# Products of zeros on the whole array ahead of the first real ones, and a new order of calls

## The edit

`warm` takes its zeros from `bonus_v`, which VectorE clears first of all, in place of `attn`, which GpSimd clears after the conv tiles. Its products have 128 rows, 128 columns of weights and 256 columns of data, in place of 96, 96 and 192, and there are 24 of them in place of 12. The lists of calls of all engines are new. The core of the diff, with the opening of each list:

```diff
-WARM = 12
+WARM = 24
...
             def warm(*units):
-                pe.wait_ge(S["padded"], 1)
+                pe.wait_ge(S["blank"], 2)
                 for u in units:
-                    mm(qk_bank[0][0:C, 0:2 * C], attn[:, 0, :], attn[:, :, :].rearrange("c p o -> c (p o)"), start=True, stop=True).then_inc(S["warmed"], 1)
+                    mm(qk_bank[0][:, 0:256], bonus_v[0][:, 0:128], bonus_v[1][:, 0:256], start=True, stop=True).then_inc(S["warmed"], 1)
...
             def constants():
+                for tile in bonus_v:
+                    v.memset(tile[:, :], 0.0).then_inc(S["blank"], 1)
...
# TensorE
-            warm(*range(6))
-            tap_weights(0, 1)
+            warm(*range(12))
+            tap_weights(*range(4))
+            warm(*range(12, 18))
+            group_deviation(0)
             group_mean(0)
-            group_deviation(0)
             group_variance(0)
-            warm(6, 7)
-            tap_weights(2, 3)
+            warm(*range(18, 24))
+            tap_weights(4)
             value_bias(0)
-            tap_weights(4)
-            warm(8)
-            qk_1x1(0)
-            warm(9)
-            qk_1x1(*range(1, 7))
-            warm(10, 11)
-            qk_1x1(7)
+            qk_1x1(*range(6))
+            out_weights()
+            qk_1x1(6, 7)
             value_1x1(0, *range(5))
-            conv(0, 0)
-            value_1x1(0, 5, 6)
-            conv(0, *range(1, 5))
-            out_weights()
-            conv(0, 5, 6)
-            gram(0, 0, 1)
+            conv(0, *range(4))
+            value_1x1(0, 5)
+            gram(0, 0)
+            conv(0, *range(4, 8))
...
# ScalarE
             qk_1x1(*range(5))
             qk_first_tap(0)
             qk_1x1(5, 6, 7)
-            value_1x1(0, *range(4))
             qk_first_tap(1)
-            copy_qk(0, 0)
-            value_1x1(0, 4, 5, 6)
+            value_1x1(0, 0, 1)
+            copy_qk(0, 0, 1)
+            normalize(0, 1)
...
# VectorE
             group_spread(0)
+            out_gain()
+            conv_weights(0, 1)
+            value_weights(0)
+            qk_weights()
             group_shift(0)
-            conv_weights(0)
-            value_weights(0)
-            conv_weights(1, 2)
-            qk_weights()
-            conv_weights(3, 4)
+            conv_weights(2, 3, 4)
             normalize(0, 0)
             qk_conv(0, 0)
-            out_gain()
-            qk_conv(0, 1)
-            statistics(1, 0, 1, 2)
...
# GpSimd
             zero_borders(0, 1)
-            clear_pad()
             zero_borders(1, 0)
             add_taps(0, 0, 0)
+            clear_pad()
+            add_taps(0, 1, 0)
             zero_borders(1, 1)
...
```

More of the change, by code:

```diff
@@ L832, in _ @@
+            gram(0, 7, 8)
+            turn(0, 19)
+            value_1x1(1, 1)
+            turn(0, 20, 21, 22)
+            gram(0, 9)
+            turn(0, 23)
+            value_bias(1)
+            turn(0, 24, 25)
+            gram(0, 10)
+            value_1x1(1, 2)
+            gram(0, 11, 12)
+            turn(0, 26, 27, 28)
+            value_1x1(1, 3)
+            turn(0, 29, 30, 31)
+            gram(0, 13, 14, 15)
+            value_1x1(1, *range(4, 8))
+            conv(1, 0, 1)
             cosines(0)
-            value_1x1(1, 6)
+            conv(1, 2, 3)
@@ L851, in _ @@
-            gram(1, 1, 2)
-            kvr_bias(0)
+            value_mean(0)
+            project(0, *range(4))
+            conv(1, 5)
+            group_mean2(0)
+            project(0, *range(4, 8))
+            group_variance2(0, 0)
+            conv(1, 6)
+            group_variance2(0, 1, 2)
+            gram(1, 0)
+            group_variance2(0, 3, 4)
+            conv(1, 7, 8)
+            keys(0, 0)
             values(0, 0)
-            keys(0, 0)
-            gram(1, 3)
-            receptances(0, 0, 1)
+            gram(1, 1)
@@ L857, in _ @@
             values(0, 1)
             keys(0, 1)
-            conv(1, 10, 11)
+            conv(1, 9)
+            gram(1, 2, 3)
             keys(0, 2)
             values(0, 2)
-            conv(1, 12, 13)
-            receptances(0, 2, 3, 4)
+            kvr_bias(0)
+            conv(1, 10)
             keys(0, 3)
-            receptances(0, 5, 6, 7)
+            conv(1, 11, 12)
+            receptances(0, 0, 1)
             values(0, 3)
+            gram(1, 4)
+            receptances(0, *range(2, 7))
@@ L867, in _ @@
             keys(0, 4)
-            conv(1, 14, 15)
+            receptances(0, 7)
+            conv(1, 13)
+            gram(1, 5)
+            conv(1, 14, 15, 16)
+            keys(0, 5)
             values(0, 4)
-            gram(1, 4)
+            conv(1, 17, 18)
+            gram(1, 6)
             values(0, 5)
-            gram(1, 5)
+            keys(0, 6)
+            gram(1, 7, 8)
+            conv(1, 19, 20)
+            keys(0, 7)
             values(0, 6)
-            keys(0, 5)
-            conv(1, 16, 17)
+            conv(1, 21, 22)
@@ L876, in _ @@
             values(0, 7)
[L877 to L883, removed]
             gram(1, 9)
-            conv(1, 22)
             keys(0, 8)
-            conv(1, 23, 24, 25)
+            conv(1, *range(23, 27))
             values(0, 8)
-            gram(1, 10, 11)
             keys(0, 9)
-            conv(1, 26, 27)
+            conv(1, 27)
+            gram(1, *range(10, 14))
@@ L902, in _ @@
             variance(0, 0)
+            cosines(1)
+            values(0, 11)
             centered(0, 1)
-            cosines(1)
+            output(0, 0)
             variance(0, 1)
-            output(0, 0)
-            values(0, 11)
+            projection_weights(1)
             centered(0, 2)
-            projection_weights(1)
-            output(0, 1)
+            project(1, 0, 1)
+            variance(0, 2)
             value_mean(1)
-            project(1, 0)
-            variance(0, 2)
-            project(1, 1, 2)
+            project(1, 2)
             centered(0, 3)
             project(1, 3)
+            output(0, 1)
             variance(0, 3)
             group_mean2(1)
-            project(1, 4, 5)
+            project(1, 4)
             centered(0, 4)
+            project(1, 5)
+            variance(0, 4)
+            group_variance2(1, 0, 1)
             project(1, 6, 7)
-            variance(0, 4)
+            centered(0, 5)
             output(0, 2)
-            group_variance2(1, 0, 1)
-            centered(0, 5)
-            output(0, 3)
             group_variance2(1, 2, 3, 4)
@@ L930, in _ @@
             keys(1, 0)
+            values(1, 0)
+            keys(1, 1)
+            rise_of(1, 0)
+            values(1, 1)
+            output(0, 3)
+            rise_of(1, 1)
             centered(0, 6)
-            values(1, 0)
-            rise_of(1, 0)
+            values(1, 2)
             variance(0, 6)
[L935 to L938, removed]
             keys(1, 2)
-            values(1, 2)
-            centered(0, 7)
+            values(1, 3)
@@ L942, in _ @@
             keys(1, 3)
             rise_of(1, 2)
+            centered(0, 7)
+            values(1, 4)
+            rise_of(1, 3)
+            keys(1, 4)
+            output(0, 4)
             variance(0, 7)
-            values(1, 3)
             numerator(1, 0)
-            keys(1, 4)
-            rise_of(1, 3)
+            rise_of(1, 4)
+            receptances(1, 0, 1)
             numerator(1, 1)
-            receptances(1, 0)
             keys(1, 5)
-            rise_of(1, 4)
-            receptances(1, *range(1, 8))
@@ L954, in _ @@
-            values(1, 4)
+            receptances(1, *range(2, 8))
             numerator(1, 2)
-            output(0, 5)
             rise_of(1, 5)
             numerator(1, 3)
-            output(0, 6)
-            keys(1, 6)
+            keys(1, 6, 7)
+            output(0, 5)
             values(1, 5)
-            keys(1, 7)
-            values(1, 6)
             rise_of(1, 6)
             numerator(1, 4)
-            values(1, 7)
+            values(1, 6)
             rise_of(1, 7)
             numerator(1, 5)
-            keys(1, 8, 9)
@@ L970, in _ @@
-            values(1, 8, 9)
+            keys(1, 8)
+            values(1, 7, 8)
             rise_of(1, 8)
+            keys(1, 9)
+            output(0, 6)
+            values(1, 9)
             numerator(1, 6)
-            values(1, 10)
             rise_of(1, 9)
+            numerator(1, 7)
             keys(1, 10)
-            numerator(1, 7)
+            output(0, 7)
             keys(1, 11)
             numerator(1, 8)
-            values(1, 11)
+            values(1, 10)
             rise_of(1, 10, 11)
@@ L981, in _ @@
             numerator(1, 9)
-            output(0, 7)
+            values(1, 11)
+            centered(1, 0)
             numerator(1, 10)
-            centered(1, 0, 1)
+            output(1, 0, 1)
+            centered(1, 1)
             variance(1, 0, 1)
-            output(1, 0, 1)
             numerator(1, 11)
@@ L989, in _ @@
             variance(1, 2)
```

(319 more changed lines are left out.)

155 lines of the change are left out of this document (54 added, 101 removed).

## What the kernel has to compute

```python
x = x + _L0_conv_ref(_gn(x), ...)   # x: (16, 96, 64, 64) f32, _gn: group norm, 32 groups of 3 channels
x = x + _L1_conv_ref(_gn(x), ...)

# L0: 1x1 convolution to q, k, v; depthwise 3x3; attention between channels, 4 heads; 1x1 projection
qkv = einsum('bchw,oc->bohw', x, w_qkv)
qkv = conv3x3_depthwise(qkv, w_dw)
q, k = l2norm(q), l2norm(k)                        # over the 4096 pixels
attn = softmax(einsum('bhcn,bhdn->bhcd', q, k) * temperature)
out = w_proj @ (attn @ v)

# L1: k, v, r by 1x1; a numerically stable RWKV recurrence over the tokens, both ways
no = maximum(o, u + kt); A = exp(o - no); Bw = exp(u + kt - no)
y = (A * p + Bw * vt) / (A * q + Bw)
h = sigmoid(r) * 0.5 * (x_fwd + x_bwd)
out = Wo @ layernorm(h)
```

## Where the time went without the edit

| | |
|---|---|
| measured, median of 3 | 386.46 us (386.14 to 389.46) |
| the profiled execution's own time | 386.03 us |
| its span, slowest core | 384.2 us (cores 376.2 to 384.2) |
| TensorE products / weight loads busy | 355.6 us (93%) / 215.0 us (56%) |
| VectorE busy | 328.9 us (86%) |
| ScalarE busy | 238.7 us (62%) |
| GpSimd busy | 35.6 us (9%) |
| mean granted TensorE clock, cores | 0.964 to 0.984 |

### Profiler output for the unedited kernel

The page is one execution under the profiler, slowest core; times in us unless marked ns, Lnnn a source line. Parts: engine busy times, 40 slices in busy tenths (PEclk is TensorE's granted clock), DMA queues, the critical chain, the costliest instruction groups (busy, mean ns, idle before and its releaser), DMA issues. The chain is left out here.

```text
span 384.2 us, 5114 instructions; the slowest of 8 cores (376.2 to 384.2 us)
## 1 busy us (share of the span) xinstructions
PE 355.6 (93%) x1714; PEld 215.0 (56%) x1714; DVE 328.9 (86%) x456; ACT 238.7 (62%) x396; POOL 35.6 (9%) x81
## 2 busy tenths in 40 slices
PE   2999999999999999899999998999999988858994
PEld 2744699988897866456788774343323322212331
DVE  3243999999979998999989999849799799999984
ACT  1005383343577439788796584719699896866573
POOL 9120022000010000000020000000100000000031
PEclk9999999999999999999999998559999999998998
DMA  7993002407413470008140210102600110111255
GB/s 192 244 236 87 3 0 46 114 0 113 135 26 59 68 179 2 0 2 259 64 72 15 61 27 7 21 2 28 158 14 0 20 20 3 41 26 43 35 68 98
DMA packets 8770, 24.84 MB, mean 65 GB/s; under 512 B 2212, under 2 KB 2436, under 8 KB 8168
## 3 DMA queue, kind: packets, MB, share of 16 engines
q1 hardware_dynamic: 6720, 18.59, 18.8%
q0 software_dynamic: 2016, 5.90, 11.2%
q10 hardware_dynamic: 8, 0.02, 0.0%
HBM read 13.43 MB, written 5.90 MB: 50 GB/s over the span
## 5 line engine op out<-in xcount | busy, mean ns | idle before, releaser
L585 PE MATMUL bank<-w_qk,conv_a 128*128 128x192 f32 x288 | 56.1, 330 | 0.0
L585 PE MATMUL bank<-w_qk,conv_b 128*128 128x192 f32 x288 | 54.6, 326 | 0.0
L585 PEld LDWEIGHTS bank<-w_qk,conv_a 128*128 128x128 f32 x288 | 47.2, 189 | 9.7 <-issue 9.7
L585 PEld LDWEIGHTS bank<-w_qk,conv_b 128*128 128x128 f32 x288 | 48.1, 190 | 0.0
L1097 ACT ACTIVATE qk_sb<-bank 128x384 f32<-128x384 f32 x32 | 15.3, 483 | 36.7 <-PE bank L585 21.0
L1444 DVE SCALAR_TENSOR_TENSOR v_conv<-kv_space,vec,v_conv 96x2048 f32<-96x2048 f32 x14 | 32.8, 2341 | 2.1 <-ACT v_conv L1075 2.0
L1549 DVE TENSOR_TENSOR_SCAN top<-derived,top,bank 128x512 f32<-128x512 f32 x24 | 30.7, 1278 | 3.3 <-PE bank L679 1.5
L1599 DVE TENSOR_TENSOR_SCAN num<-keep_space,num,gain_space 128x512 f32<-128x512 f32 x24 | 30.7, 1281 | 2.9 <-PE bank L734 2.2
L1444 DVE SCALAR_TENSOR_TENSOR v_conv<-mix_space,vec,v_conv 96x2048 f32<-96x2048 f32 x14 | 32.8, 2345 | 0.2
L1575 DVE TENSOR_TENSOR_SCAN den<-keep_space,den,gain_space 128x512 f32<-128x512 f32 x24 | 30.7, 1277 | 2.7 <-ACT gain_space L1176 2.3
L598 PEld LDWEIGHTS bank<-qk_sb 128*96 128x96 f32 x256 | 24.3, 164 | 7.7 <-issue 5.2
(11 more groups left out here) (200 smaller groups left out, 666.3 us busy)
## 6 DMA issues: line engine op xcount, KB each, us to landing
xy<-x_dram SPq DMA_DIRECT2D x8, 384.0 KB, 9.5
out_dram<-v_conv POOLq DMA_DIRECT2D x14, 192.0 KB, 3.8
conv_c<-x_dram SPq DMA_DIRECT2D x12, 128.0 KB, 4.6
v_conv<-ring_space POOLq DMA_DIRECT2D x2, 768.0 KB, 8.6
out_dram<-xy SPq DMA_DIRECT2D x1, 1536.0 KB, 9.2
conv_a<-x_dram SPq DMA_DIRECT2D x8, 144.0 KB, 5.4
conv_b<-x_dram SPq DMA_DIRECT2D x8, 144.0 KB, 4.0
out_dram<-xy SPq DMA_DIRECT2D x1, 1152.0 KB, 6.3
```

Source lines behind the costliest of these rows:

```text
L585: ins = mm(acc, rows, weight, start=(b == 0), stop=(b == 6))
```

## On the chip

The kernel now needs 3.6% less time.

The kernel after takes 372.18 us (median of 4, 371.76 to 372.96) against 386.39 us (median of 4, with one run more than in the table above): a ratio of 0.9636, 95% interval 0.9616 to 0.9657, or 14.2 us less. The span of its slowest core is 369.9 us, and its cores lie within 367.7 to 369.9 us, where those of before ran from 376.2 to 384.2 us.

The account below looks back on a forecast made before the run. VectorE's start was taken to wait on TensorE's slow q and k 1x1 products; starting 8 us earlier gives 386.5 - 8 = 378.5, the new order about 1 us, the low-clock stretch possibly taking part back: 378 us, range 372 to 385.

Parts of the forecast that it names:

- what bounds the start: VectorE's tap chain, begun at 35.15 us, idles 8.82 us for q and k 1x1 products at 866 ns a record.
- the whole start reaches the end: VectorE is 97% busy from 60 to 100 us, so nearly all of the 8 us earlier start shortens the kernel.
- the start: First taps on VectorE begin at about 27 us, 8 us earlier.
- the shift of the norm: In the opening, the shift at 18.63 us comes 1 to 2 us earlier, its small products being first and quicker.
- from the first 1x1 product to the chain: The 1x1 products between 24.45 and 36.50 us halve, down to ScalarE's pace, saving 4 to 6 us.
- why these zeros and not the old ones: At TensorE's start, zeros on all 128 rows and columns from about 2 us should bring the higher pace; 96 x 96 didn't.
- The rival named for a slower time: Zeros don't raise the pace: 24 cost 22 us in TensorE's queue, start about 6 us later, 392 us; slower, chance 0.10.
- the new order of the later calls: The new order of calls was taken as worth about 1 us.
- the long stretch at the lower clock near 240 us: From 250 to 260 us, granted clock 0.60, VectorE busy 4.96 of 10 us: can stay or grow, taking part back.

## Looking back

### Why the prediction was right, and which steps were off

**The main cause.** The kernel became faster because TensorE's first real products run at the higher pace, held through the opening by products of zeros that stand between its thin products, those of four rows or of one column. VectorE's chain of taps therefore starts at 26.05 to 27.4 us in place of 35.15 to 35.6 us. With the new zeros and TensorE's opening alone changed, and every other call in its old place, the kernel took 376.08 us, ratio 0.9737, 10.3 of the 14.2 us; with the same zeros in the old order of calls it took as long as before, ratio 0.9995; with the new order and the old zeros the chain started at 34.6 us and the kernel took 384.1 us.

**Right: what bounds the start.** The forecast said that VectorE waits 8.82 us for 1x1 products that run at the lower pace, and that they would halve. The wait is 1.02 us now on the slowest core and 0.91 to 2.87 us on the others, and six records of 512 columns take 2.84 us, 473 ns each, against 866 ns. (What the forecast calls eight products are eight records, that is four products; the ratio is the same.)

**Right: the whole start reaches the end.** The forecast passed 8 us of earlier start on in full, because VectorE is busy 97% of the following stretch. On two cores without a long stretch at the lower clock the span was 376.2 us before and 367.4 us with the new zeros and TensorE's opening alone, 8.8 us less, for starts at 35.16 and 26.29 us, 8.9 us apart.

**Off in size: the time.** It was put at 378 us, range 372 to 385, a gain of 8 us from the start and 1 us from the later order. Measured are 372.18 us, at the lower end of that range, with 9.1 us from the start and some 4 to 5 us from what comes later. The forecast didn't work out the second part at all, so that its time came this near is in part luck.

**Off in its parts: the start.** It was put at about 27 us and came at 26.05 us on the slowest core. Two of its terms fit there: the shift of the norm 1.1 us earlier (forecast 1 to 2 us), and from the first 1x1 product to the chain 5.85 us in place of 10.70 us, 4.85 us less (forecast 4 to 6 us). Together these make 5 to 8 us, and the forecast took the upper end. The term that was left out is what lies between the shift and the first 1x1 product: 2.64 us in place of 5.82 us, 3.2 us less. In the kernel before TensorE had zeros, products of four rows and products of one column to do there, all at the lower pace; now part of them stands ahead of the shift, and the rest runs at the higher pace. The reason given for the shift, that its small products come first, doesn't hold either: in the new order more zeros and more products of four rows stand ahead of them. With the old zeros in this order the shift came at 22.16 us, 3.5 us later than before; only the higher pace pays for it. By core the shift ranged from 17.56 to 18.89 us, between 1.1 us earlier and 0.25 us later, because four cores lost the pace for about 3.5 us before the moment products.

**Wrong: why these zeros and not the old ones.** The forecast took the whole array for what raises the pace. With 24 products of 96 rows and columns from 2 us on, the first 24 records took 8.80 us, 367 ns each, so these rose too. Whether they rose where the old zeros did not because they start earlier, run for longer or have 256 columns is open. What the whole array does is to keep the pace or bring it back in time: the small ones lost it on all eight cores before 20 us, six of them for at least 6 us, and the kernel took 379.06 us. Where the zeros stand matters as much: with all 24 ahead of everything the clock was at 0.50 on every core behind the thin products, and the kernel took 379.27 us. The forecast had no term for losing the pace again, and that is also the real danger in the change: the new zeros in the old order lost it on all cores and gained nothing. The rival named for a slower time, zeros that don't raise the pace at all, didn't occur.

**Mis-sized: the new order of the later calls.** It was put at 1 us; between the kernel with the new zeros and TensorE's opening alone (376.08 us) and the whole change (372.18 us) lie 3.9 us. Between the fastest cores of the two there is nothing: 367.4 us against 367.7 us. The difference is the long stretch at the lower clock near 240 us, which the forecast said could stay or grow. In the kernel before it left VectorE 3.9 us less work within 30 us (from 225 to 255 us 25.21 us busy at a mean clock of 0.71 on core 2, 29.11 us at 1.00 on core 4), and 5.3 us less within the 40 us up to 265 us; those two spans are 384.2 and 376.2 us. In the profiled execution of the kernel after no core stays low for more than about 7 us there, and its cores are within 2.2 us of each other.

**What keeps that stretch short.** The traces tie it to the new order, whatever the zeros and the start. From 220 to 270 us the mean granted clock was 0.93 or more on all 40 cores of the five profiled kernels with the new order, whose chains start anywhere from 24.9 to 34.6 us. In the three with the old order of the later calls it was 0.80 to 0.90 on 9 of 24 cores. The other runs agree: in the four of the kernel after no core had a mean clock under 0.973 over the whole run, while in the four with TensorE's opening alone changed that its ratio rests on 11 of 32 were under 0.967. The rows from 220 to 270 us of the kernel before (core 2), of the one with TensorE's opening alone changed (core 7) and of the kernel after (core 3, one of its lowest):

```profile
220.00:270.00 50.00, 47.82 (x182) 24.28 (x180) 42.46 (x78) 31.97 (x61) 2.38 (x3) 0.80 0.11 18
220.00:270.00 50.00, 48.02 (x164) 19.84 (x162) 40.38 (x76) 30.33 (x60) 3.17 (x4) 0.80 0.22 45
220.00:270.00 50.00, 46.63 (x195) 16.86 (x194) 44.75 (x82) 38.30 (x75) 3.17 (x4) 0.93 0.22 44
```

Which of the moved calls does it is open. Nor does the order rule out such a stretch elsewhere: with the old zeros in the new order one core of eight had a mean clock of 0.56 from 315 to 330 us and VectorE busy 8.43 of 15 us, against 14.18 us on another core at 1.00, with spans of 382.0 and 375.7 us.

### What to carry to other kernels

Where thin products (few rows, or a single column) come before the first wide ones, put products of zeros between them, without idle time, up to the first wide one. In this kernel it was there that the pace was lost, and an early rise that was lost again was worth nothing (ratio 0.9995). When the first heavy products of a kernel take twice as long a record as the same shapes later, look for what waits on them: here a faster opening of TensorE moved VectorE's start by 9 us, and the whole kernel by about as much. Compare the cores one by one, since the metric is the slowest of them: with 12 zeros in place of 24, a marginal opening, the cores of one execution lay 8.8 us apart. Look past the opening too, since the kernel before had 8.0 us between its cores from a stretch at the lower clock near 240 us.

### What the runs showed of the hardware

- In the kernel before the granted clock reads 1.00 through an opening in which 512-column records take 866 ns, about twice the 446 ns of later. Only after a first rise does the column show the low state, as 0.50. Until then the pace must be read from the durations of records.
- A TensorE that counts as busy all the time can lose the higher pace. With zeros on 96 rows and columns it was busy 2.00 of 2 us in each window from 10 to 20 us on one core, and the clock averaged 0.79 from 18 to 20 us and 0.50 from 20 to 26 us. The Trainium skill, "TensorE: Matmul & The Clock Gate", section "HAM oscillation — how this bites in real kernels", ties the fall to waits between groups of matmuls. The new zeros in the old order of calls, with 2.90 us idle and a mean clock of 0.54 from 12 to 18 us, agree; the busy windows of the small zeros show a fall without such a wait.
- The same program falls or holds by the core: with 12 zeros in place of 24 one core averaged 0.86 from 16 to 24 us and another 0.50. The Trainium skill, "TensorE: Matmul & The Clock Gate", section "What's actually happening", says that the moment of the rise differs from run to run. The kernel after agrees by the core, with 6.98 to 8.19 us for its first 24 records of zeros; with 12 zeros the fall and the return differed as well, and moved the start of VectorE's chain by up to 6.4 us.
